# Gathers spread over the tiles and shifted ahead, transposes moved three banks later

## The diff under test

Five gathers are issued before the first group. Within a group eleven gathers are issued as three, three, three and two for each tile: one behind the first add of a tile that has three, and two behind the last add of every tile, where before two stood behind each of the first six adds of a group. The transposes move from behind bank 5 to behind bank 8 (from 9 to 12 in the group after the turn, from 9 to 8 in group 0), and ScalarE's copy of them, which stands two banks later in its program, moves along. In the group after the turn one gram moves from bank 14 to 16.

```diff
--- before.py
+++ after.py
@@ -44,6 +44,8 @@
 X2R = 8
 GR = 4
 WARM_UP = 9
+AHEAD = 5
+GATHER_AT = (5, 8, 11, 14, 16)
 CHUNKS = M * H // COLS
 PICKED = 4
 PICK_Q = 4
@@ -56,11 +58,11 @@
 REDUCE_Q = 6
 
 TURN = HALF
-X0B_Q = [9 if g in (0, TURN + 1) else 5 for g in range(G)]
+X0B_Q = [12 if g == TURN + 1 else 8 for g in range(G)]
 GRAM = [((3, DG * g - 2), (13, DG * g - 1), (23, DG * g), (34, DG * g + 1)) for g in range(G)]
 GRAM[0] = ((23, 0), (34, 1))
 GRAM[TURN] = ((3, HT - 2), (10, HT - 1))
-GRAM[TURN + 1] = ((1, HT), (4, HT + 1), (7, HT + 2), (14, HT + 3), (23, HT + 4), (34, HT + 5))
+GRAM[TURN + 1] = ((1, HT), (4, HT + 1), (7, HT + 2), (16, HT + 3), (23, HT + 4), (34, HT + 5))
 LAYER3_Q, LAYER3_STEPS = 13, 27
 IN_SBUF = (0, TURN + 1, TURN + 2)
 IN_PSUM = tuple(L for L in range(G) if L not in IN_SBUF)
@@ -721,6 +723,10 @@
                 pool.indirect_dma_start(rows_in[0:n, g % 2, t * D:(t + 1) * D], None, table,
                                         bass.IndirectOffsetOnAxis(ap=idx[0:n, c:c + 1], axis=0)).then_inc(gathered[g % 2], 16)
 
+            def gather_next(n):
+                if 2 + n // TG < G:
+                    gather(2 + n // TG, n % TG)
+
             def add_base(c0, c1):
                 pool.tensor_tensor(idx[:, c0:c1], ids_sb[:, c0:c1], base_sb[:].to_broadcast([ROWS, c1 - c0]),
                                    ALU.add).then_inc(idx_ready, 1)
@@ -734,6 +740,8 @@
             pool.wait_ge(idx_ready, 2)
             for t in range(TG):
                 gather(1, t)
+            for n in range(AHEAD):
+                gather_next(n)
             for g in range(G):
                 for j in range(DG):
                     dst = sums[:, (g * DG + j) % NJ, MB:2 * MB, :].rearrange("p s o -> p (s o)")
@@ -744,9 +752,10 @@
                         if e > 2:
                             pool.wait_ge(pool_added, add)
                         pool.tensor_tensor(dst, dst, scaled[:, add % SR, :], ALU.add).then_inc(pool_added, 1)
-                        for t in (2 * slot, 2 * slot + 1):
-                            if g + 2 < G and t < TG:
-                                gather(g + 2, t)
+                        if e == 2 and GATHER_AT[j + 1] - GATHER_AT[j] == 3:
+                            gather_next(g * TG + GATHER_AT[j])
+                    gather_next(g * TG + GATHER_AT[j + 1] - 2)
+                    gather_next(g * TG + GATHER_AT[j + 1] - 1)
 
 
 def kernel(**inputs):
```

## The computation

```python
e = jnp.stack([tbl_0[ids[:, 0]], ..., tbl_39[ids[:, 39]]], axis=1)   # (512, 40, 16)
x = x0 = e
for k in (k0, k1, k2):                                               # 128 outputs each
    x = jnp.einsum('bhd,bmd,ohm->bod', x, x0, k)
    outputs.append(jnp.sum(x, axis=-1))
z = jnp.concatenate(outputs, axis=1)
h = jnp.concatenate([z, dense_ctx], axis=1)
h = jnp.maximum(h @ W_top1 + b_top1, 0.0)
h = jnp.maximum(h @ W_top2 + b_top2, 0.0)
y = h @ W_top3
```

## Where the time went without the edit

| what | value |
|---|---|
| time, median of 3 runs (lowest to highest) | 711.43 us (711.23 to 713.32) |
| profiled execution, its own time | 710.12 us |
| span of the profiled execution | 708.0 us |
| TensorE matmuls busy | 663.3 us (94%) |
| VectorE busy | 533.0 us (75%) |
| GpSimd busy | 463.8 us (65%) |
| ScalarE busy | 445.3 us (63%) |
| granted TensorE clock | 1.00 in every stretch |
| GpSimd adds, line 746 | 224, mean 1292 ns |
| GpSimd gathers, line 721 | 176, mean 990 ns |
| one group, steady part (233.3 to 271.6 us) | 38.3 us, TensorE busy 37.07, VectorE 32.28, ScalarE 27.02, GpSimd 28.84 |

### One profiled run, no edit

How to read it: one execution, slowest core, us unless ns; L and a number is a source line. 1 busy time by engine, 2 the same in 40 slices (tenths; PEclk the granted TensorE clock), 3 DMA queues, 4 the chain that set the end, 5 groups by cost and what they waited for, 6 DMA issues and landing times.

```text
span 708.0 us, 10305 instructions
## 1 busy us (share of the span) xinstructions
PE 663.3 (94%) x2645; PEld 485.7 (69%) x2645; DVE 533.0 (75%) x1376; ACT 445.3 (63%) x1537; POOL 463.8 (65%) x406
## 2 busy tenths in 40 slices
PE   0899999999999999999999999999999999999998
PEld 0576767767676767676677767676767676767776
DVE  2568889798888888888955558888888787898920
ACT  1275867767676858576753554676767685868811
POOL 5758686868687777868582385486877777555520
PEclk9999999999999999999999999999999999999999
DMA  7122246331312222222323001223121222210000
GB/s 229 49 81 54 78 118 199 98 84 49 78 42 60 63 50 73 57 80 51 86 49 87 1 18 39 80 51 86 47 54 54 50 79 58 71 47 2 0 1 0
DMA packets 54762, 45.20 MB, mean 64 GB/s; under 512 B 35129, under 2 KB 37809, under 8 KB 54449
## 3 DMA queue, kind: packets, MB, share of 16 engines
q1 hardware_dynamic: 48659, 39.75, 20.3%
q0 software_dynamic: 5632, 1.33, 1.8%
q10 hardware_dynamic: 414, 3.48, 1.5%
HBM read 9.31 MB, written 0.00 MB: 13 GB/s over the span
## 4 chain that ended last, share of the span: by engine, by line
PE 46%; POOL 33%; issue 14%; DVE 3%; ACT 2%; DMA 1%; POOLq 0%; SPq 0%; DVEq 0%; ACTq 0%
POOL rows_in L721 20%; POOL sums L746 13%; PE ps_y L320 10%; PE ps_y L321 10%; PE ps_y L322 10%; PE ps_z L351 5%; PE ps_x L303 4%; PE ps_tail L331 3%; DVE sums L485 2%; ACT scaled L588 2%; DVE prod L515 1%; DMA base_sb<-base 1%; PE ps_y L465 0%; PE ps_z L389 0%; PE ps_z L362 0%
## 5 line engine op out<-in xcount | busy, mean ns | idle before, releaser
L746 POOL TENSOR_TENSOR sums<-sums,scaled 128x512 f32<-128x512 f32 x224 | 288.6, 1292 | 163.9 <-ACT scaled L588 152.5
L485 DVE SCALAR_TENSOR_TENSOR sums<-ps_y,x_g,sums 128x128 f32<-128x128 f32 x1152 | 319.9, 346 | 95.1 <-PE ps_y L322 76.7
L588 ACT ACTIVATE scaled<-ps_y,x_g 128x128 f32<-128x128 f32 x896 | 253.8, 386 | 121.8 <-PE ps_y L322 121.0
L320 PE MATMUL ps_y<-k_hi,x_hi 128*128 128x512 f32 x640 | 316.2, 494 | 5.8 <-DVE sums L485 4.4
L321 PE MATMUL ps_y<-k_lo,x_hi 128*128 128x512 f32 x640 | 253.1, 396 | 0.0
L322 PE MATMUL ps_y<-k_hi,x_lo 128*128 128x512 f32 x640 | 252.7, 395 | 0.0
L721 POOL DMA_INDIRECT rows_in<-table,idx x176 | 174.3, 990 | 43.1 <-issue 30.0
L588 ACT ACTIVATE sums<-ps_y,x_g 128x128 f32<-128x128 f32 x512 | 146.5, 370 | 81.5 <-PE ps_y L322 81.0
L320 PEld LDWEIGHTS ps_y<-k_hi,x_hi 128*128 128x128 f32 x640 | 120.2, 188 | 62.3 <-issue 20.3
L321 PEld LDWEIGHTS ps_y<-k_lo,x_hi 128*128 128x128 f32 x640 | 120.6, 188 | 48.2 <-issue 22.9
L494 DVE TENSOR_REDUCE x_k<-sums 128x128 f32<-128x1024 f32 x64 | 127.6, 1994 | 29.4 <-issue 24.2
(11 more groups left out here) (69 smaller groups left out, 154.8 us busy)
## 6 DMA issues: line engine op xcount, KB each, us to landing
second<-x_t SPq DMA_DIRECT2D x108, 240.0 KB, 3.3
first<-x_t SPq DMA_DIRECT2D x45, 80.0 KB
rows_in<-table,idx POOLq DMA_INDIRECT x176
gram<-k ACTq DMA_DIRECT2D x1, 2560.0 KB, 14.2
k_sb<-k SPq DMA_DIRECT2D x1, 2560.0 KB, 9.6
x_t<-x_t SPq DMA_DIRECT2D x28, 80.0 KB
blocks<-x_g SPq DMA_DIRECT2D x128, 10.0 KB
x_t<-rows_in SPq DMA_DIRECT2D x28, 27.5 KB
```

The costliest lines, as they stand in the source:

```text
L320: pe.matmul(y[:], hi, k1_hi[:, ks], start=True, stop=False)
L485: dve.scalar_tensor_tensor(out=acc, in0=y, scalar=s, in1=acc, op0=ALU.mult, op1=ALU.add).then_inc(mac_done, 1)
L588: ins = act.activation(dst[:, i * H:(i + 1) * H], ps_y[q % YR][:, i * H:(i + 1) * H], ACT.Copy, scale=x0_g[:, g % GR * DG + j, n * MB + i: ...
L746: pool.tensor_tensor(dst, dst, scaled[:, add % SR, :], ALU.add).then_inc(pool_added, 1)
```

## A guess before measuring

TensorE, busy 94% of the span, was taken to bound the kernel. From 711.4 us, 15.8 us (transposes) and 5 us (GpSimd's late adds) came off and 1.5 us (the turn) was added: 692 us, range 687 to 702.

## Timing with the edit

The edit saved 2.8% of the run time.

| what | before | after |
|---|---|---|
| time, median (lowest to highest) | 711.57 us (711.23 to 713.32) | 691.53 us (690.11 to 692.44) |
| ratio to before, 95% interval | | 0.9718 [0.9705, 0.9731] |
| span of the profiled execution | 708.0 us | 690.5 us |
| TensorE busy / idle in the span | 663.3 / 44.7 us | 662.9 / 27.6 us |
| distance of one group's start from the next | 38.3 us | 36.8 us |

The profiled execution of after was the longest of its four (mean granted clock 0.998, and 0.98 from 600 us on; the two at a clock of 1.0 had spans of 688.1 and 689.0 us), and that of before, at 710.12 us, was shorter than its timed runs, so the two spans differ by 17.5 us. The kernel is 20.0 us faster by the medians. In the two profiles TensorE's busy time is the same, so what went was its idle time.

A forecast was written before the change was run, and what follows sets the result against it.

The forecast's parts named there:

- The one new wait: Group at the turn: the gram after bank 10 needs a ScalarE copy issued only behind bank 10; 1.5 us lost, once.
- the transposes' copy at bank 10: Groups other than the turn's: ScalarE's copy at bank 10 is due by the gram at 13, about 0.4 us to spare.
- the plain sum: Whole kernel: 711.4 us less 15.8 us for the transposes and 5 us for GpSimd, plus 1.5 us, gives 692 us.
- the late wait: Second tile of a group: VectorE's late multiply-adds, after GpSimd's late adds, hold TensorE for 4.4 us in all.
- The transposes' term: Transposes waiting for ScalarE's gram copy: 14.2 us idle; with drain and refill 1.13 us a group, about 15.8 us won.
- The gathers' term: GpSimd's late second-tile adds: spread gathers end VectorE's 2.22 us reduce wait and TensorE's 4.4 us; 5 us with refill.
- a possible delay at the start: Before the first group: five early gathers delay the first adds, part of the slower case of about 715 us, chance 0.05.

## Looking back

### Why the prediction was right, and where its terms were not

The main cause of the 20.0 us: GpSimd's adds for the second tile of a group no longer end late, and only because of that does the end of the transposes' wait for ScalarE turn into time. With the gathers changed alone the kernel took 703.5 us against 710.4 us (ratio 0.9899); with the transposes moved alone it took 710.0 us (0.998); with both it took 691.5 us against 711.6 us (0.9718). The two parts are worth 6.9 and 0.4 us each by itself and 20.0 us together.

What was right:

- TensorE's idle time is what was won: its busy time stayed (663.3 and 662.9 us), its idle time fell from 44.7 to 27.6 us. That TensorE bounds the kernel holds for the kernel after; before, GpSimd's run set the length of a steady group (below).
- Moving the transposes three banks later covers the wait for the gram's copy: 14.2 us of waiting became none, with 1.2 us to spare.
- Spread gathers let the second tile's adds end in time. The reduce that waited 2.22 us for them now has 5.0 us to spare, and TensorE's 4.4 us of waiting for VectorE's sums are gone.
- The one new wait, of a gram for the transposes' copy in the group at the turn (half of the batch), was forecast as 1.5 us and is 1.6 us.
- In the other groups the transposes' copy at bank 10 was to be ready about 0.4 us before the gram at bank 13; it was 0.6 us.

What was not:

- The step that failed is the plain sum of 15.8 us (the transposes' wait) and 5 us (GpSimd's late adds), as if each part could be had by itself. The sum holds for both changes together, but the transposes' 15.8 us were read as idle time of the engine that bounds the kernel. They lay beside a stretch that another engine set: from GpSimd's first add of a group to TensorE's matmul behind the late reduce it took 25.74 us before and 25.80 us with the transposes moved alone, while TensorE's wait for VectorE grew from 4.4 to 15.9 us. The profile before showed it: the chain that ended last lay 33% on GpSimd, and in a steady group that began at 231.78 us it stayed with GpSimd from 234.46 to 253.81 us. The lengths of a steady group fit: 38.35 us before, 38.40 us with the transposes moved alone, 37.81 us with the gathers changed alone, 36.83 us with both. The prediction read the size of the late wait (0.3 us a group) as the size of GpSimd's part, when a wait that is left at the end of such a run shows only by how much that run is longer than TensorE's own path, the pause in it included.
- The transposes' term was too large. The loss was taken against a distance of 0.23 us between matmuls, but transposes that wait for nothing start 0.32 us after a matmul, and the next bank 0.37 us after them. From the last matmul to the next bank it was 1.69 us before and 0.69 us after: 1.00 us a group, 14.0 us in 14 groups, less the 1.6 us at the turn, so some 12.4 us against the 15.8 - 1.5 = 14.3 us of the prediction. The medians give 12.0 us (703.5 to 691.5 us), or 13.1 us as what is left of the 20.0 us after the gathers' 6.9 us.
- The gathers' term was too small: 6.9 us measured for 5 us. With the gathers changed alone a group fell from 38.35 to 37.81 us, 0.54 us in some 12 groups. The idle of that wait was 0.3 us in most groups, but the matmul behind it started 0.43 us later than without it.
- The last two errors, 1 to 2 us too much and 1.9 us too little, nearly cancel. That 692 us met 691.5 us so closely is in part luck.

That the gathers can be spread at all hangs on the shift by half a group, to which the prediction gave no term except as a possible delay at the start. With the spread but without the shift the kernel took 774.3 us: the transposes waited for the landing, 44.7 us in all.

### What to carry to other kernels

A wait of the busiest engine is worth its length only if no other engine's unbroken run of work spans it. Look for a later wait in the same period, however short, and follow its releasers back: here VectorE's sums led to GpSimd, busy since about the first wait. Where such a run is found, free that engine first; the two changes can then be worth more together than the sum of each alone (here 20.0 us against 6.9 and 0.4 us). Work that an engine does on the side belongs behind the last item that others wait for. If it then lands later it has to be started earlier, or its landing becomes the new wait.

### What the runs showed of the hardware

A wait of TensorE can cost again after it has ended: in the kernel whose gathers were spread but not started ahead, the granted clock was 0.70 in the stretch of 5 us that holds most of an idle of 3.46 us and 0.62 in the next one, and the matmuls behind the idle started 0.43 us apart instead of 0.23 us, which is the lower of the two levels (1.2 and 2.4 GHz). The waits of about 1 us in the kernel before did nothing of the kind; the clock was 1.00 in every stretch read there. The Trainium skill, "TensorE: Matmul & The Clock Gate", section "What's actually happening", describes a clock gate whose idle state is 1.2 GHz and which activity releases to 2.4 GHz; the trace agrees, with 0.43 us between matmuls against 0.23 us.

GpSimd's gathers keep it busy for 0.99 to 1.00 us each, and about 0.3 us lie between two in a row; together that is as much as an add of 128x512 (1.29 us). Eleven gathers a group are therefore about as much of its time as eleven adds, though all 176 of them move only 1.33 MB.
